# Feed-forward of an audio tower: pairs of chunks in a PSUM bank, and other places for the recurrence's parts and the routing weights

**Profile.** The page is one execution under the profiler, slowest core; times in us unless marked ns, Lnnn a source line. Parts: engine busy times, 40 slices in busy tenths (PEclk is TensorE's granted clock), DMA queues, the critical chain, the costliest instruction groups (busy, mean ns, idle before and its releaser), DMA issues. The chain is left out here.

```text
span 7664.4 us, 270488 instructions
## 1 busy us (share of the span) xinstructions
PE 6017.9 (79%) x110960; PEld 5269.7 (69%) x110960; DVE 4309.5 (56%) x8175; ACT 4626.2 (60%) x12586; POOL 4136.6 (54%) x1564
## 2 busy tenths in 40 slices
PE   8889788787688777787876887874777766778999
PEld 6777677666676666676666776673666665667888
DVE  2222277776676776676775777764455544543222
ACT  4444466666566666666665666665776666665444
POOL 0000078887488887488884788882455444441000
PEclk9999999898899988899888998886888888888999
DMA  2222322322322222322223223213001101000000
GB/s 44 47 47 45 104 50 44 95 68 39 102 50 66 68 67 40 104 52 63 68 69 96 49 47 93 68 38 123 18 19 41 42 13 39 16 13 16 17 20 10
DMA packets 778799, 404.41 MB, mean 53 GB/s; under 512 B 687242, under 2 KB 728468, under 8 KB 772116
## 3 DMA queue, kind: packets, MB, share of 16 engines
q1 hardware_dynamic: 777620, 387.35, 21.1%
HBM read 188.07 MB, written 178.19 MB: 48 GB/s over the span
## 5 line engine op out<-in xcount | busy, mean ns | idle before, releaser
L317 DVE TENSOR_REDUCE sums<-prod 128x64 f32<-128x4288 f32 (+31 forms) x640 | 1950.6, 3048 | 746.7 <-issue 468.9
L1568 PE MATMUL ffn_up<-ffn_x2T,ffn_w 128*128 128x256 f32 x3200 | 888.5, 419 | 398.9 <-ACT ffn_hid L1622 396.6
L290 POOL TENSOR_TENSOR prod<-SA,expo 128x3840 f32<-128x3840 f32 x160 | 1152.6, 7204 | 0.0
L290 POOL TENSOR_TENSOR prod<-KU,expo 128x3840 f32<-128x3840 f32 x160 | 1152.3, 7202 | 0.0
L1622 ACT ACTIVATE ffn_hid<-ffn_up,ffn_b 128x256 f32<-128x256 f32 x1600 | 690.9, 472 | 613.2 <-PE ffn_up L1568 605.1
L764 PE MATMUL xps<-X,PQ 64*64 64x64 f32 x20480 | 898.5, 231 | 119.0 <-ACT PQ L1131 88.3
L1568 PEld LDWEIGHTS ffn_up<-ffn_x2T,ffn_w 128*128 128x128 f32 x3200 | 595.9, 206 | 553.9 <-ACT ffn_hid L1622 479.4
L791 PE MATMUL ring<-PQ 64*64 64x64 f32 x20480 | 899.5, 227 | 96.5 <-ACT kqT L1116 71.1
L275 POOL TENSOR_TENSOR prod<-KU,expo 128x576 f32<-128x576 f32 (+11 forms) x240 | 708.0, 2964 | 490.5 <-ACT expo L379 490.0
L1579 PEld LDWEIGHTS ffn_dn<-ffn_w,ffn_hid 128*128 128x128 f32 x6400 | 900.6, 218 | 90.9 <-ACT ffn_hid L1622 48.8
L1579 PE MATMUL ffn_dn<-ffn_w,ffn_hid 128*128 128x128 f32 x6400 | 904.5, 302 | 52.5 <-ACT ffn_hid L1622 45.6
(11 more groups left out here) (126 smaller groups left out, 10580.8 us busy)
## 6 DMA issues: line engine op xcount, KB each, us to landing
s_scratch<-level SPq DMA_DIRECT2D x640, 128.0 KB, 2.7
SA<-s_scratch SPq DMA_DIRECT2D x20, 2048.0 KB, 14.5
KU<-s_scratch SPq DMA_DIRECT2D x20, 2048.0 KB, 9.5
rk_scratch<-soft SPq DMA_DIRECT2D x160, 128.0 KB, 2.6
rkrow<-soft SPq DMA_DIRECT2D x80, 256.0 KB, 2.4
u_scratch<-X SPq DMA_DIRECT2D x160, 128.0 KB, 2.7
z_scratch<-zrow SPq DMA_DIRECT2D x160, 128.0 KB, 2.7
h_scratch<-Z SPq DMA_DIRECT2D x80, 256.0 KB, 2.9
```

Source lines behind the costliest of these rows:

```text
L290: pool.tensor_tensor(self.value_columns(g, t, m, D), self.state_of(g, t)[:, m:D, :], self.expo[g][:, m:D].unsqueeze(2).to_broadcast([P, D ...
L317: dve.tensor_reduce(self.sums[g][:, t % 2, :], self.value_columns(g, t, 0, columns(t)).rearrange("p s d -> p d s"), AX_X, ALU.add).then_in ...
L1568: pe.matmul(up[slot][:, 0:T], w1[:, e, f * P:(f + 1) * P], x2T[par][:], start=True, stop=True)\
```

**Old kernel.**

- median of 3 runs: 7672.96 us
- the profiled execution: 7666.26 us
- its span: 7664.4 us
- busy: TensorE matmul / weight load: 6017.9 us (79%) / 5269.7 us (69%)
- busy: VectorE, ScalarE, GpSimd: 4309.5, 4626.2, 4136.6 us
- mean granted TensorE clock: 0.885 of full speed

**Computes.**

```python
h = tok(x)                                   # framed MDCT
h = h + attn(layernorm(h))                   # fast weights, then a recurrence over 64 steps
h = h + ffn(layernorm(h))

# the recurrence in attn, for each frame and head, over t
qh = softmax(h)
R  = R + (bt * (vt - R @ kt))[..., :, None] * kt[..., None, :]
h  = zt + R @ qh

# ffn: 2 shared experts and 8 routed ones, 128 -> 512 -> 128, top 2 of 8
hs     = gelu(einsum('td,nfd->ntf', t, sw1) + sb1);  shared = einsum('ntf,ndf->td', hs, sw2) + sb2.sum(0)
probs  = softmax(t @ gate_w.T + gate_b);  top_v, top_i = top_k(probs, 2)
cw     = zeros_like(probs).at[arange(T)[:, None], top_i].add(top_v)
hr     = gelu(einsum('td,efd->etf', t, rw1) + rb1);  oe = einsum('etf,edf->etd', hr, rw2) + rb2
return shared + einsum('etd,te->td', oe, cw)
```

**Modification.**

- `up`: two chunks share a bank, one in each half, so that three banks hold six chunks. TensorE waits for a free pair, ScalarE for a full pair.
- `turn_cw`, `turned_cw`, `bias_products` and `add_bias` move from the end of the batch before to experts 4 and 5 of the batch itself; expert 0 is added first, and waits for `cw` alone.
- `route` is cut in two: the second half, `choose`, stands ahead of the addition of expert 8, the first half ahead of that of expert 7.
- The recurrence's parts on ScalarE come 2 chunks earlier (AHEAD 9 to 7), those on VectorE one expert earlier (DVE_LEAD 1), and GpSimd's reciprocal root stands at 0.30 of a batch, not at 0.20.

```diff
@@ -86,7 +86,7 @@
 def batch_position(i, f):
 
 
-    return TILE_0_END + (PART_START[-1] - TILE_0_END) * max(0.0, i + f) / BESIDE
+    return TILE_0_END + (PART_START[-1] - TILE_0_END) * min(BESIDE, max(0.0, i + f)) / BESIDE
 
 
 def beside_batch(i, f, until):
@@ -1402,7 +1402,9 @@
         dn_read = sem("dn_read")
         out_out = sem("out_out")
         ROUTER = 14
-        AHEAD = 9
+        AHEAD = 7
+        ROUTE_PART_2 = 8
+        DVE_LEAD = 1
 
         def schedule(eng, prologue, body, recurrence_through=None):
 
@@ -1419,6 +1421,10 @@
 
         def early(i, n):
             return isinstance(i, int) and i < n
+
+        def up_half(n):
+
+            return up[n // 2 % 3][:, n % 2 * T:(n % 2 + 1) * T]
 
         block = ctx.enter_context(nc.Block())
         weights = ((ident[:], ident_d), (wout[:], wout_d), (gatew[:], gatew_d), (gateb[:], gateb_d),
@@ -1485,8 +1491,8 @@
                 elif not early(j, 1):
                     if k == 0:
                         pe.wait_ge(x2T_ok, j)
-                    else:
-                        pe.wait_ge(cwT_ok, j)
+                    elif not early(j, 2):
+                        pe.wait_ge(cwT_ok, j - 1)
                 for c in range(HD // P):
                     last = pe.transpose(tp[k % 2][:, c * P:(c + 1) * P], hs[:, k, c * P:(c + 1) * P], ident[:])
                 last.then_inc(hsp_full, 1)
@@ -1499,19 +1505,25 @@
 
             def logits(j, par):
                 pe.wait_ge(x2T_ok, j + 1)
+                if not early(j, 1):
+                    pe.wait_ge(bias_ok, j)
                 for k in range(B):
                     last = pe.matmul(op[:, k * NE:(k + 1) * NE], x2T[par][:, k * P:(k + 1) * P], gatew[:],
                                      start=True, stop=True)
                 last.then_inc(logit_full, 1)
 
-            def turn_cw(j, par):
+            def turn_cw(j, par, follows):
                 pe.wait_ge(cw_ok, j + 1)
+                if follows:
+                    pe.wait_ge(hsT_ok, B * (j + 1) + B)
                 for k in range(B):
                     last = pe.transpose(tp[1][0:EXPERTS, k * P:(k + 1) * P], cw[par][:, k, :], ident[:])
                 last.then_inc(cwp_full, 1)
 
-            def bias_products(j):
+            def bias_products(j, follows):
                 pe.wait_ge(cwT_ok, j + 1)
+                if follows:
+                    pe.wait_ge(stream_ok, B * (j + 1) + B)
                 for k in range(B):
                     last = pe.matmul(op[:, k * IN:(k + 1) * IN], cwT[:, k, :], b2[:], start=True, stop=True)
                 last.then_inc(bias_full, 1)
@@ -1522,8 +1534,6 @@
                     project(0, k)
                 turn_x2(0)
                 logits(0, 0)
-                turn_cw(0, 0)
-                bias_products(0)
                 pe.wait_ge(weights_in[1], 16 * 3)
 
             def body(i, par, follows, beside):
@@ -1540,18 +1550,18 @@
                             turn_x2(i + 1)
                         if e == 8:
                             logits(i + 1, 1 - par)
-                        if e == 9:
-                            turn_cw(i + 1, 1 - par)
+                    if e == 4:
+                        turn_cw(i, par, follows)
+                    if e == 5:
+                        bias_products(i, follows)
                 expert_down(i, EXPERTS - 1)
-                if follows:
-                    bias_products(i + 1)
 
             def project(i, k):
                 pe.wait_ge(hsT_ok, B * i + k + 1)
                 if k:
                     pe.wait_ge(stream_ok, B * i + k)
                 elif not early(i, 1):
-                    pe.wait_ge(bias_ok, i)
+                    pe.wait_ge(router, ROUTER * (i - 1) + 1)
                 for c in range(HD // P):
                     last = pe.matmul(op[:, 0:IN], hsT[:, k % 2, c, :], wout[:, c, :],
                                      start=(c == 0), stop=(c == HD // P - 1))
@@ -1560,12 +1570,11 @@
             def expert_up(i, e, par):
                 for f in range(FC):
                     n = e * FC + f
-                    slot = n % 3
-                    if n >= 3:
-                        pe.wait_ge(hid_ok, EXPERTS * FC * i + n - 2)
-                    elif not early(i, 1):
-                        pe.wait_ge(hid_ok, EXPERTS * FC * i)
-                    pe.matmul(up[slot][:, 0:T], w1[:, e, f * P:(f + 1) * P], x2T[par][:], start=True, stop=True)\
+                    if n % 2 == 0 and n >= 6:
+                        pe.wait_ge(hid_ok, EXPERTS * FC * i + n - 4)
+                    elif n % 2 == 0 and not early(i, 1):
+                        pe.wait_ge(hid_ok, EXPERTS * FC * i + (-2, 0, -4)[n // 2])
+                    pe.matmul(up_half(n), w1[:, e, f * P:(f + 1) * P], x2T[par][:], start=True, stop=True)\
                         .then_inc(up_full, 1)
 
             def expert_down(i, e):
@@ -1614,12 +1623,13 @@
                 for e in range(EXPERTS):
                     for f in range(FC):
                         n = e * FC + f
-                        act.wait_ge(up_full, EXPERTS * FC * i + n + 1)
+                        if n % 2 == 0:
+                            act.wait_ge(up_full, EXPERTS * FC * i + n + 2)
                         if f == 0 and e >= 2:
                             act.wait_ge(dn_full, EXPERTS * i + e - 1)
                         elif f == 0 and not early(i, 1):
                             act.wait_ge(dn_full, EXPERTS * i + e - 1)
-                        act.activation(hid[e % 2][:, f, :], up[n % 3][:, 0:T], ACT.Gelu, bias=b1[:, n:n + 1])\
+                        act.activation(hid[e % 2][:, f, :], up_half(n), ACT.Gelu, bias=b1[:, n:n + 1])\
                             .then_inc(hid_ok, 1)
                         if beside:
                             recurrence.on_act(act, PAIRS - 1, beside_batch(i, (n - AHEAD) / 40, (n - AHEAD + 1) / 40))
@@ -1644,11 +1654,11 @@
 
             def body(i, par, follows, beside):
                 if beside:
-                    recurrence.on_pool(pool, PAIRS - 1, beside_batch(i, 0.0, 0.2))
+                    recurrence.on_pool(pool, PAIRS - 1, beside_batch(i, 0.0, 0.30))
                 if follows:
                     rstd_of(i + 1)
                 if beside:
-                    recurrence.on_pool(pool, PAIRS - 1, beside_batch(i, 0.2, 1.0))
+                    recurrence.on_pool(pool, PAIRS - 1, beside_batch(i, 0.30, 1.0))
 
             pool.wait_ge(consts_ok, 3)
             schedule(pool, lambda: rstd_of(0), body)
@@ -1684,15 +1694,19 @@
 
             def add_bias(j, par):
                 dve.wait_ge(bias_full, j + 1)
+                dve.wait_ge(dn_read, EXPERTS * j + 6)
                 dve.tensor_tensor(acc[par][:].rearrange("p k d -> p (k d)"), op[:, 0:T],
                                   acc[par][:].rearrange("p k d -> p (k d)"), ALU.add).then_inc(bias_ok, 1)
 
             def add_expert(i, par, e):
                 dve.wait_ge(dn_full, EXPERTS * i + e + 1)
-                if e:
+                if e == 6:
+                    dve.wait_ge(bias_ok, i + 1)
+                elif e:
                     dve.wait_ge(dn_read, EXPERTS * i + e)
                 else:
-                    dve.wait_ge(bias_ok, i + 1)
+                    dve.wait_ge(cw_ok, i + 1)
+                    dve.wait_ge(stream_ok, B * i + B)
                 for k in range(B):
                     last = dve.scalar_tensor_tensor(out=acc[par][:, k, :], in0=dn[e % 2][:, k * IN:(k + 1) * IN],
                                                     scalar=cw[par][:, k, e:e + 1], in1=acc[par][:, k, :],
@@ -1703,32 +1717,33 @@
                 for k in range(B):
                     stream(0, 0, k)
                 normalise(0, 0)
-                route(0, 0)
-                turned_cw(0)
-                add_bias(0, 0)
+                route(0)
+                choose(0, 0)
                 recurrence.on_dve(dve, PAIRS - 1, FIRST_STEPS)
 
             def body(i, par, follows, beside):
                 for e in range(EXPERTS):
                     if follows and e == 7:
-                        route(i + 1, 1 - par)
+                        route(i + 1)
+                    if follows and e == ROUTE_PART_2:
+                        choose(i + 1, 1 - par)
                     add_expert(i, par, e)
                     if follows:
                         if e < B:
                             stream(i + 1, 1 - par, e)
                         if e == 5:
                             normalise(i + 1, 1 - par)
-                        if e == 7:
-                            turned_cw(i + 1)
-                        if e == 9:
-                            add_bias(i + 1, 1 - par)
+                    if e == 4:
+                        turned_cw(i)
+                    if e == 5:
+                        add_bias(i, par)
                     if beside:
-                        recurrence.on_dve(dve, PAIRS - 1, beside_batch(i, e / 10, (e + 1) / 10))
-
-            def route(i, par):
-
```

(12 more changed lines are left out.)

**Predicted.** Engines waiting for each other were taken to bound the first 24 batches, TensorE the last 16. 7673 us less 80 for deeper PSUM and 25 for the batches alone gave 7568 us, range 7450 to 7665.

**Effect.** The kernel now needs 2.4% less time.

| | before | after |
|---|---|---|
| median | 7671.16 us (4 runs) | 7490.18 us (4 runs, 7469.14 to 7507.22) |
| ratio, 95% interval | | 0.9762 [0.9735, 0.9788] |
| the profiled execution's time / span | 7666.26 / 7664.4 us | 7484.54 / 7482.3 us |
| 24 batches beside the recurrence | 1688 us | 1516 us |
| the next 15 batches, alone | 678 us | 668 us |

The kernel is 181 us faster, where 105 had been forecast. The last two stretches are taken between the copies of `x2T`, one a batch: from the first batch's to the 25th's, and from there to the 40th's. So 172 us came beside the recurrence, at 63.2 us a batch where it had been 70.3.

A forecast was written before the change was run, and what follows sets the result against it.

The forecast's parts named there:

- What bounds it: First 24 batches bound by engines waiting for each other in program order, about 55 us each; last 16 by TensorE, 40.
- Deeper PSUM, 80 us: Beside the recurrence, TensorE can go on some 2 us while ScalarE is there; 80 of 271 us Gelu waits return.
- The places of the parts: Beside the recurrence: no gain given; VectorE led a tenth of a batch ahead appears only as a danger.
- the rival: In 24 batches, TensorE stands at bias products behind VectorE, 3 us more each than won: 7720 us; slower: 0.09 chance.
- Routing, net nothing beside the recurrence: Beside the recurrence, TensorE's 60 us transposition goes, but a wait at the bias products comes back; net nothing.
- Alone, 25 us: In the last 16 batches: 2.1 us less for transposition, 1.1 back, small Gelu waits partly gone; some 1.6 each, 25 us.
- The clock: On TensorE, shorter idle stretches at a better clock bring a little; no size of its own was given.

**Why the prediction was right in its direction and too small.**

The main cause of the 181 us is that engines which run in program order wait less for each other where the feed-forward stands beside the recurrence: 172 us of the gain lie there. Two things brought it. One is six chunks of up-products in PSUM instead of three. Alone it made the kernel 90 us faster (7574 us against 7664), and taken away from the whole change it cost 58 us (ratio 0.9838 against 0.9762). The other is earlier work on the engines beside TensorE, and two parts of the change give it, largely in each other's place. The recurrence's parts at their new places brought 90 us alone (7573 us against 7663) and 89 on top of the six chunks (7485 us). The routing's move brought 83 us alone (7579 us) and 72 on top of the six chunks (7502 us). With all three the kernel took 0.9762 of its time before, against 0.9761 without the routing's move and 0.9783 without the new places; neither step is clear of the noise of some 20 us. So the six chunks add to either of the other two, and the third part adds little or nothing.

- *What bounds it.* It was said that the first 24 batches are bound by engines that wait for each other, the last 16 by TensorE. That holds: 172 of the 182 us between the profiled spans came beside the recurrence. But the batches had been read as 55 and 40 us long; they took 70.3 and 44.4. The kernel before begins its feed-forward at 5233 us, not near 5600 as its description has it, so the stretch with the waits was some 370 us longer than thought. No term was built on these lengths.
- *Deeper PSUM, 80 us.* TensorE was to run on while ScalarE is in the recurrence, and to win 80 us of its waits for Gelus. Right. The six chunks alone gave 84 us beside the recurrence, and taken away from the whole change they cost 80 there (and gave 14 back in the batches alone). TensorE's waits for Gelus, without one long wait of the first batch, fell from 402.5 to 316.5 us with the six chunks alone.
- *The places of the parts.* This is the step that failed. The prediction gave them no term of their own; VectorE's lead appears in it only as a danger, in the rival that ended at 7720 us. With only the places changed the kernel took 7573 us, 90 less. ScalarE stood 204 us before the next softmax of the recurrence for VectorE's result; it was 118 us with the places alone and 106 after the whole change. VectorE, which came late to its recurrence parts, came earlier: with the places alone it stood 78 us for GpSimd's products, where it had stood 39. The sum had been made from TensorE's waits, and this one is ScalarE's; but TensorE waits for the Gelus behind it, and with the places alone that wait fell from 442 to 345 us. The places are three edits, on ScalarE, VectorE and GpSimd, and which of them won the time stays open.
- *Routing, net nothing beside the recurrence.* The gain at the transposition was to be eaten up by a new wait at the bias products. That failed for the routing alone, which won 53 us beside the recurrence, and on top of the six chunks, where it won 68. It came out right only because the places changed too, and that was luck. With six chunks and places already there, the routing's move took 73 us from TensorE's wait for the routing weights (158 to 85), and the waits for Gelus grew by 67 (225 to 292): the wait changed its name. That TensorE has by then got ahead of ScalarE and VectorE is argued from these sums; no run shows what holds all the best kernels at the same time.
- *Alone, 25 us.* Too much: 10 us, most of them in the first of these batches; the steady ones went from 44.4 to 44.6 us in 11 of 14 and to 43.0 in three. The sum took 2.1 us off for the transposition and put 1.1 back. The 1.1 measured 1.02 us at the bias products. But a wait of 2.11 us for the last expert's Gelus, behind the exponentials' table loads, had lain hidden under the 2.09 us at the transposition and took its place, so TensorE idles 1.04 us more in a batch. What makes a batch of 43.0 us is the clock: the granted clock fell once in every steady batch of the kernel before (0.63 over 4.5 us), and in 11 of 14 of the changed one. With the routing moved and one chunk to a bank, with or without the new places, that idle stretch was 1.64 us, the clock fell in none of the 14, and they took 43.0 us.
- *The rival.* TensorE does stand at the bias products, 85 us in all, or 2.1 us a batch. But 104 us of waiting at the transposition went for it, so it cost nothing on balance.
- *The clock.* "A little" had been expected from it. TensorE's busy time fell by 76 us for the same matmuls, as the granted clock beside the recurrence rose from 0.82 to 0.87. That is up to two fifths of the gain, and it comes with the shorter waits.

The terms of the sum came to 105 us. With 90 for the places and 10 for the batches alone in place of 25 they would have been 180, with nothing for the routing on top of the places.

**What to carry to other kernels.**

Where several engines run long programs in order beside each other, read the waits of all of them, also of those that are not the bottleneck: moving the recurrence's parts on VectorE, ScalarE and GpSimd was worth as much here as doubling the PSUM ring (90 us each). Before a wait is counted as won, look in the timeline at what ends just after it, because that becomes the next wait. Gains of parts may add (90 and 90 gave 180), and a part that is worth 83 us alone may be worth nothing beside them, so try the combinations before keeping all of it.

**What the runs showed of the hardware.**

The same idle stretch of TensorE had different ends in otherwise equal batches. In all 14 steady batches of the changed kernel it stood 2.11 us for a Gelu. In three of them the clock stayed at 2.4 GHz (1.00 granted over the 4.5 us that follow). In the other eleven it dropped for part of that time. In one of these 0.63 was granted over 4.5 us, between full speed and the 0.5 of the 1.2 GHz level, and the 16 down-products and eight matmuls behind the idle stretch took 5.65 us together instead of 3.94. The batch took 44.6 us with the fall and 43.0 without, so a fall cost 1.6 us. With 1.64 us of idle time in that place, in the kernels with the routing moved and one chunk to a bank, it never fell, and with 2.09 us at the transposition, in the kernel before, it fell in every steady batch. What decides between the two ends after 2.11 us no run shows. With the routing's move alone, where all steady batches take 43.0 us, the granted clock over 400 us is 1.00:

```profile
7050.00:7450.00 400.00, 374.46 (x2569) 337.63 (x2568) 112.74 (x495) 199.07 (x427) 6.20 (x9) 1.00 0.07 18
```

The Trainium skill, "TensorE: Matmul & The Clock Gate", names the same two levels, 1.2 and 2.4 GHz. By its levels, as an estimate, 24 matmuls wholly at the lower one would take twice their time; here it was 1.4 times, and by the granted clock of 0.63 the lower level held for only part of the stretch.
